# A decoder layer on eight cores: the weight sums' matmul moved ahead of the transposes of x, all loads issued by one queue with x first, and more filler matmuls in the self-attention output

## The chip, the cores and the metric

The kernel runs on the 8 cores of one Trainium2 chip. Every core does the same work on two of the sixteen sequences, and no core waits for another. The metric is the device time in microseconds (us) of the slowest core. TensorE is called PE here (PEld is its weight load), VectorE DVE, ScalarE ACT, GpSimd POOL and SyncE SP.

## The reference, cut to what matters

One decoder layer of dimension 256, with three blocks, each behind a layer norm and each added back to x:

```
x = x + attn(layernorm(x))      # 16 heads of 16, causal; "bitlinear" projections:
                                #   activations rounded to 8 bits by row,
                                #   weights to -1, 0, 1 with a threshold from mean(|w|) over ALL of w_qkv
x = x + xattn(layernorm(x), ctx)# 16 heads of 128, RMS norm on q and k, Wq Wk Wv Wo in float32
x = x + ffn(layernorm(x))       # base 256x256 + low-rank shared part + 2 of 6 low-rank experts
```

What matters for the change: the ternary q, k and v weights can't be made before the sum of the magnitudes of all three is known, so everything in the self-attention stands behind three loads, their sums and one matmul that adds the sums over the 128 partitions.

## The kernel before, in words

A core holds its 128 tokens (2 sequences of 64) on the 128 partitions. There is no scheduler: each engine has one hand-written list of instructions, tied to the others' by semaphores.

**Head.** SP issues `w_raw` (w_qkv, three loads of 256 KB), `ctxT_sb`, `Wk_sb`, `wp_raw`, `Wv_sb`, `g2_sb`, `Wo_sb`, `Wq_sb` and the feed-forward weights, in that order; ACT issues the load of `x_sb`. PE runs 14 filler matmuls on zeros (`warm`, L844). DVE makes the quantised x (`xq`, L595 to L623). ACT sums the magnitudes of `w_raw` (L389) and DVE a part of the third (L627, columns of `wsum`). PE transposes `xq` (L955), runs 6 fillers and then the sums' matmul (L961), whose result DVE reads as `wtot` (L632). From there follow thresholds (`below_at`), `minus` (L538) and the ternary weights (L553), the q, k and v matmuls (L971, L1013), scores (L1001), softmax, and the output.

**Fillers between waits.** The cross-attention's keys, values and the products of values with Wo don't depend on x. Their matmuls fill PE while the self-attention's DVE and ACT steps run: `keys(i)` (L855), `values(i)` (L867; one is 4 heads) and `value_outputs(hp)` (L892, read into `VWo`). Their results pass through three banks used in turn, in the order of the list `RING`; ACT reads them (`read`), and a fill may start when the fill three places ahead in the list has been read. Five more fills (`LATE`) use the banks `at[0]` and `at[1]` and are read by DVE (`late_read_out`, L588).

**Middle and tail.** Behind the output projection (L1063) come `x1`, `xc2`, its transposes (L1073), `queries(j)` (L903, j = 0 to 3, read by DVE into `qT`), the squares of keys on POOL (`keys_squared`, L351, `k_sq`) and their scaling (`keys_scaled`, L358), transposed keys (`keys_by_channel`, L876, read into `kgT`), sums of query squares (L912), cross scores in two halves of 8 heads (L922), exponentials on ACT (`cross_numerators`, L431, `Pb`), normalisation on DVE (`cross_probs`, L758), transposes (`probs_by_key`, L936) and `cross_output` (L944). The feed-forward block ends the program; 4 fillers stand there behind the base matmul (L1130).

Of the kernel before, what the change touches and what calls it, by code (L numbers as in the profile page):

```python
# [20 lines left out]
ALU = mybir.AluOpType  # L21
# [9 lines left out]
DIM = 256  # L31
# [17 lines left out]

WARM_UP = 14  # L50
WARM_SUMS = 6
WARM_TERNARY = 8
LN_EPS = 1e-5
RMS_EPS = 1e-5
QUANT_MIN = 1e-5
QMAX = 127.0
ROUND = 1.5 * 2.0**23
MASKED = -1e30
# [3 lines left out]
def decoder_block(nc, x, ctxT, w_selfT, w_projT, Wk, Wv, Wo, Wq, g2, ffn_w, ffn_low, ffn_bias, out):  # L62
    with ExitStack() as stack:
# [9 lines left out]
        def flat(t):  # L73
            return t.rearrange("p a b -> p (a b)")
# [163 lines left out]

        RING = "c0 c1 c2 c3 v0 v1 v2 v3 k0 k1 k2 k3 o0 o2 o5 p1 o7".split()

# [21 lines left out]
        def late_claim(pe, fill):  # L262
            n = LATE.index(fill)
            if n < 2:
                pe.wait_ge(qT_r, CHUNKS)
            else:
                pe.wait_ge(late_read, n - 1)
# [22 lines left out]
        def _(sp):  # L290
            half = HEADS * XD // 2

            def key_weights(i):
                sp.dma_start(Wk_sb[:, i * half:(i + 1) * half], Wk[:, i * half:(i + 1) * half]).then_inc(ld_wk[i], 16)

            for i in range(3):
                sp.dma_start(w_raw[:, i], w_selfT[i]).then_inc(ld_self[i], 16)
# [23 lines left out]
        def _(pool):  # L321
# [27 lines left out]
            def keys_squared(j):  # L349
                ring_is_read(pool, f"c{j}")  # L350
                pool.tensor_tensor(k_sq[:, chunk(j), :], k_tok[:, chunk(j), :], k_tok[:, chunk(j), :],  # L351
                                   ALU.mult).then_inc(k_sq_r, 1)

            def keys_scaled(j):

                pool.wait_ge(k_rms_r, j // 2 + 1)
                pool.wait_ge(k_sq_r, j + 1)
                pool.tensor_tensor(k_tok[:, chunk(j), :], k_tok[:, chunk(j), :], by_head(k_ss[:, 5, chunk(j)], CH, XD),  # L358
                                   ALU.mult).then_inc(k_scaled, 1)
# [4 lines left out]
            keys_squared(1)  # L364
            keys_squared(2)
            keys_scaled(0)
            keys_scaled(1)
            keys_squared(3)
            keys_scaled(2)
# [9 lines left out]
        def _(act):  # L379
            act.dma_start(x_sb[:], x).then_inc(ld_x, 16)  # L380
            act.preload_act_table_set("natural_log_exp_and_others")

            def weight_magnitudes(i):

                raw = (w_raw[:, 0], w_raw[:, 1], w_raw[:, 2, 0:1], wp_raw[:])[i]
                n = DIM if i == 2 else KT * DIM
                col = (0, 1, 2, 4)[i]
                act.wait_ge(ld_self[i] if i < 3 else ld_wproj, 16)
                act.activation(w_abs[:, i, 0:n], raw.rearrange("p k c -> p (k c)"), ACT.Abs,  # L389
                               accum_out=wsum[:, col:col + 1]).then_inc(wsum_r, 1)  # L390
# [96 lines left out]
            act.wait_ge(xc2_tp, 1)  # L487
            act.activation(flat(xc2T[:]), small[:, 0:KT * P], ACT.Copy).then_inc(xc2T_r, 1)
            keys_rms(1)
            read("v3")  # L490
            query_squares(0)
# [10 lines left out]
            query_rms(1)  # L502
            read("o0")
            cross_numerators(1, 0, 4)
            read("o2")
            cross_numerators(1, 4, HP)
# [18 lines left out]
        def _(dve):  # L525
# [58 lines left out]
            def late_read_out(fill):  # L584
# [41 lines left out]
            dve.wait_ge(ld_self[2], 16)  # L626
            dve.tensor_reduce(wsum[:, 3:4], w_raw[:, 2, 1, :], AX.X, ALU.add,  # L627
                              apply_absolute_value=True).then_inc(wsum_half_r, 1)
# [139 lines left out]
            cross_shift(0)  # L768
            query_read(3)
            query_mean_squares(1)  # L770
            query_rms(1)
            cross_largest(1)
            cross_shift(1)
            cross_probs(0)
            late_read_out("o1")
            late_read_out("p0")
# [62 lines left out]
        def _(pe):  # L839
# [110 lines left out]
            pe.wait_ge(warm_r, 1)  # L950
            warm(WARM_UP)
            pe.wait_ge(ident_b_r, 1)
            pe.wait_ge(xq_r, 1)
            for k in range(KT):
                last = pe.transpose(at[0][:].bitcast(BF16)[:, k * P:(k + 1) * P], xq[:, k * P:(k + 1) * P], ident_b[:])  # L955
            last.then_inc(xq_tp, 1)
            warm(WARM_SUMS)
            pe.wait_ge(ones_r, 1)
            pe.wait_ge(wsum_r, 3)
            pe.wait_ge(wsum_half_r, 1)  # L960
            pe.matmul(small[:, 0:4], ones[:], wsum[:, 0:4], start=True, stop=True).then_inc(wtot_mm, 1)  # L961
            warm(WARM_TERNARY, pair[0])
# [88 lines left out]
            keys(3)  # L1051
            values(0)


# [3 lines left out]
            last.then_inc(oq_tp, 1)  # L1058
            values(1, (0,))
            pe.wait_ge(oqT_r, 1)  # L1060
# [3 lines left out]
            last.then_inc(proj_mm, 1)  # L1064
            values(1, (1,))
            values(2)

# [6 lines left out]
            last.then_inc(xc2_tp, 1)  # L1074
            values(3, (0,))
            pe.wait_ge(x1_r, 1)
            pe.wait_ge(xc2T_r, 1)
            queries(0)
            values(3, (1,))
            keys_by_channel(0)  # L1080
# [7 lines left out]
            keys_by_channel(3)  # L1088
            value_outputs(0)
            query_squares(1)  # L1090
            cross_scores(1)
            value_outputs(1)
            probs_by_key(0)
            value_outputs(2)
            value_outputs(3)
# [35 lines left out]
            last.then_inc(base_mm, 1)  # L1131
            warm(4)

# [65 lines left out]
```

## Time and profile before

| | |
|---|---|
| median of 3 runs | 66.9 us (66.87 to 67.2) |
| the profiled execution's own time | 66.99 us |
| its span on the slowest core (core 3), first to last instruction | 65.2 us |
| spans of the eight cores | 64.1 to 65.2 us |
| what lies around the span | 66.99 - 65.2 = 1.8 us |
| busy on core 3 | PE 55.5, PEld 38.8, DVE 37.0, ACT 30.2, POOL 13.4 us |

The profile is of one execution. The time is that of the slowest core, and each core's span starts with its own first instruction, so a gain counts only where the core that ends last afterwards has it. Busy time isn't a bound here: PE's 55.5 us contain all fillers.

### The profile page before, as it was taken

How to read it: one execution, taken by the hardware profiler on the slowest of the kernel's cores; microseconds unless marked ns; L12 is line 12 of the kernel's file. 1: busy time of each engine (PE TensorE's matmuls, PEld its weight loads, DVE VectorE, ACT ScalarE, POOL GpSimd, SP SyncE). 2: the span in 40 equal slices, each digit the busy share in tenths (PEclk: the TensorE clock that was granted, in tenths of full speed). 3: DMA queues.
4: the chain of work that ended last, by engine and by line, in shares of the span. 5: the costliest groups of instructions: out<-in, count | busy, mean ns of one | idle time of the engine just before them, and what ended most of it. 6: DMA issues, size and time to landing. Idle time of an engine off the chain costs nothing.

```text
span 65.2 us, 1502 instructions; the slowest of 8 cores (64.1 to 65.2 us)
## 1 busy us (share of the span) xinstructions
PE 55.5 (85%) x568; PEld 38.8 (59%) x568; DVE 37.0 (57%) x115; ACT 30.2 (46%) x91; POOL 13.4 (21%) x37
## 2 busy tenths in 40 slices
PE   2999299879989965989999999894899999989730
PEld 1333053647757954979999998590665566438210
DVE  4008909984968989740893474039925403487540
ACT  2503920350797263650369659994675063034100
POOL 6880000000046920089019100000000000000400
PEclk9999999999999999999999999999999999999997
DMA  0498978988998999982000000000000000000002
GB/s 0 89 346 230 252 163 334 412 239 244 344 342 279 324 342 347 322 325 88 15 0 5 10 0 0 0 0 0 0 0 10 0 0 0 0 0 0 0 0 80
DMA packets 3302, 8.38 MB, mean 129 GB/s; under 512 B 496, under 2 KB 1120, under 8 KB 3296
## 3 DMA queue, kind: packets, MB, share of 16 engines
q1 hardware_dynamic: 3152, 8.17, 39.4%
q10 hardware_dynamic: 144, 0.13, 0.6%
q8 instruction: 4, 0.07, 0.4%
q14 instruction: 2, 0.02, 0.1%
HBM read 8.17 MB, written 0.13 MB: 127 GB/s over the span
## 4 chain that ended last, share of the span: by engine, by line
PE 49%; DVE 26%; ACT 9%; DMA 7%; issue 4%; DVEq 0%; ACTq 0%
PE bank L903 9%; PE bank L892 8%; DMA x_sb<-x 7%; PE bank L944 6%; ACT Pb L431 5%; PE bank L867 4%; PE bank L844 3%; PE bank L876 2%; PE bank L1001 2%; ACT kgT L410 2%; DVE wpT L553 2%; DVE minus L538 2%; PE bank L936 2%; PE bank L912 2%; PE bank L922 2%
## 5 line engine op out<-in xcount | busy, mean ns | idle before, releaser
L844 PE MATMUL bank<-warm_in 128*128 128x512 bf16 x39 | 11.9, 458 | 1.2 <-DVE warm_in L590 1.2
L844 PEld LDWEIGHTS bank<-warm_in 128*128 128x128 bf16 x39 | 4.3, 116 | 6.8 <-issue 3.7
L903 PE MATMUL bank<-xc2T,Wq_sb 128*128 128x128 f32 x64 | 7.9, 277 | 0.2 <-issue 0.2
L892 PE MATMUL bank<-Wo_sb,vT 128*64 128x256 f32 x64 | 7.9, 384 | 0.0
L351 POOL TENSOR_TENSOR k_sq<-k_tok 128x512 f32<-128x512 f32 x4 | 4.7, 1188 | 14.5 <-ACT k_tok L404 14.5
L903 PEld LDWEIGHTS bank<-xc2T,Wq_sb 128*128 128x128 f32 x64 | 7.5, 192 | 0.4 <-issue 0.3
L431 ACT ACTIVATE Pb<-bank,b_shift,q_ss 128x64 f32<-128x64 f32 x16 | 6.3, 403 | 0.9 <-DVE b_shift L750 0.9
L375 POOL TENSOR_TENSOR x2b<-x,bias_sb 128x256 f32<-128x256 f32 x1 | 0.7, 725 | 24.6 <-DVE gate L819 24.6
L358 POOL TENSOR_TENSOR k_tok<-k_tok,k_ss 128x512 f32<-128x512 f32 x4 | 4.1, 1040 | 7.8 <-DVE k_ss L532 7.8
L892 PEld LDWEIGHTS bank<-Wo_sb,vT 128*64 128x64 f32 x64 | 4.2, 137 | 2.2 <-issue 0.5
L588 DVE COPY VWo<-bank 128x512 f32<-128x512 f32 x4 | 2.7, 686 | 3.6 <-PE bank L892 3.6
L855 PE MATMUL bank<-Wk_sb,ctxT_sb 128*128 128x256 f32 x16 | 4.5, 398 | 0.0
L412 ACT ACTIVATE VWo<-bank 128x512 f32<-128x512 f32 x4 | 2.4, 592 | 4.5 <-PE bank L892 4.5
L867 PE MATMUL bank<-ctxT_sb,Wv_sb 128*128 128x128 f32 x32 | 4.4, 277 | 0.0
L570 DVE TENSOR_REDUCE k_ss<-k_sq 128x4 f32<-128x512 f32 x4 | 2.7, 678 | 2.5 <-POOL k_sq L351 2.5
L726 DVE COPY qT<-bank 128x512 f32<-128x512 f32 x4 | 2.8, 688 | 2.4 <-PE bank L903 2.4
L867 PEld LDWEIGHTS bank<-ctxT_sb,Wv_sb 128*128 128x128 f32 x32 | 4.0, 191 | 0.1
L944 PE MATMUL bank<-VWo,PTb 128*64 128x256 f32 x32 | 3.8, 382 | 0.0
L404 ACT ACTIVATE k_tok<-bank 128x512 f32<-128x512 f32 x4 | 2.4, 591 | 1.9 <-PE bank L855 1.9
L431 ACT ACTIVATION_READ_ACCUMULATOR Pb<-bank,b_shift,q_ss 128x1 f32 x16 | 3.2, 203 | 0.0
L410 ACT ACTIVATE kgT<-bank,g 128x512 f32<-128x512 f32 x4 | 2.7, 680 | 0.9 <-PE bank L876 0.9
L944 PEld LDWEIGHTS bank<-VWo,PTb 128*64 128x64 f32 x32 | 2.2, 137 | 1.4 <-DVE VWo L588 0.4
(180 smaller groups left out, 94.7 us busy)
## 6 DMA issues: line engine op xcount, KB each, us to landing
Wo_sb<-Wo SPq DMA_DIRECT2D x4, 512.0 KB, 15.3
Wq_sb<-Wq SPq DMA_DIRECT2D x4, 512.0 KB, 15.5
Wk_sb<-Wk SPq DMA_DIRECT2D x2, 512.0 KB, 9.1
Wv_sb<-Wv SPq DMA_DIRECT2D x2, 512.0 KB, 11.9
w_raw<-w_selfT SPq DMA_DIRECT2D x3, 256.0 KB, 5.0
ffn_sb<-ffn_w SPq DMA_DIRECT2D x1, 374.0 KB, 16.6
wp_raw<-w_projT SPq DMA_DIRECT2D x1, 256.0 KB, 9.7
bias_sb<-ffn_bias SPq DMA_DIRECT2D x1, 131.0 KB, 16.8
```

What stands on the lines that cost most here:

```text
L351: pool.tensor_tensor(k_sq[:, chunk(j), :], k_tok[:, chunk(j), :], k_tok[:, chunk(j), :], ALU.mult).then_inc(k_sq_r, 1)
L358: pool.tensor_tensor(k_tok[:, chunk(j), :], k_tok[:, chunk(j), :], by_head(k_ss[:, 5, chunk(j)], CH, XD), ALU.mult).then_inc(k_scaled, 1)
L410: act.activation(flat(kgT[:, chunk(i), :]), src, ACT.Identity, scale=g[:]).then_inc(ring_read, 1)
L431: last = act.activation(Pb[:, h, :], pair[t][:, (h - t * HP) * SEQ:(h - t * HP + 1) * SEQ], ACT.Exp, bias=b_shift[:, h:h + 1], scale=q_ss[ ...
L570: dve.tensor_reduce(k_ss[:, 0, chunk(i)], k_sq[:, chunk(i), :], AX.X, ALU.add).then_inc(k_ss_r, 1)
L726: dve.tensor_copy(flat(qT[:, chunk(j), :]), at[j % 2][:]).then_inc(qT_r, 1)
L844: pe.matmul(to[:], warm_in[:, 0:P], warm_in[:], start=True, stop=True)
L855: last = pe.matmul(ring_bank(f"c{i}")[:, to], ctxT_sb[:], Wk_sb[:, i * CH * XD:(i + 1) * CH * XD][:, to], start=True, stop=True)
L867: last = pe.matmul(ring_bank(f"v{i}")[:, q * P:(q + 1) * P], Wv_sb[:, h * XD:(h + 1) * XD], ctxT_sb[:], start=True, stop=True)
L892: last = pe.matmul(dst[halves[q], b * DIM:(b + 1) * DIM], vT[:, 2 * hp + q, halves[b]], Wo_sb[:, 2 * hp + q, :], start=True, stop=True)
L903: last = pe.matmul(at[j % 2][:, q * P:(q + 1) * P], Wq_sb[:, j, k, q * XD:(q + 1) * XD], xc2T[:, k, :], start=k == 0, stop=k == KT - 1)
L944: last = pe.matmul(small[halves[b], 0:DIM], PTb[:, hp, halves[b]], VWo[:, hp, b, :], start=hp == 0, stop=hp == HP - 1)
```

## The change

Five edits. The load of x moves from ACT's queue to the head of SP's. The sums' matmul goes ahead of the transposes of `xq`; the 6 fillers between them go, and 14 fillers ahead of both become 17; ACT's share of the third weight's columns falls from 256 to 160 and DVE's rises from 256 to 352 of 512. `values(1)` is moved whole ahead of the wait for `oq`, each later filler goes one place up, and `value_outputs(0)` stands ahead of `queries(0)`; with it `o0` moves ahead of the `k` fills in `RING`, and ACT reads `v3` and `o0` before it turns to the second half of the keys' RMS. POOL squares the last chunk of keys before it scales the first. On DVE the first half's normalisation and the read of `o1` go ahead of the second half's RMS. The 4 last fillers go.

```diff
-WARM_UP = 14
-WARM_SUMS = 6
+WARM_UP = 17
+ACT_SHARE = 160
-        RING = "c0 c1 c2 c3 v0 v1 v2 v3 k0 k1 k2 k3 o0 o2 o5 p1 o7".split()
+        RING = "c0 c1 c2 c3 v0 v1 v2 v3 o0 k0 k1 k2 k3 o2 o5 p1 o7".split()
-                pe.wait_ge(qT_r, CHUNKS)
+                pe.wait_ge(qT_r, CHUNKS - 1 + n)
+            sp.dma_start(x_sb[:], x).then_inc(ld_x, 16)
             for i in range(3):
                 sp.dma_start(w_raw[:, i], w_selfT[i]).then_inc(ld_self[i], 16)
...
             keys_squared(2)
+            keys_squared(3)
             keys_scaled(0)
             keys_scaled(1)
-            keys_squared(3)
...
-            act.dma_start(x_sb[:], x).then_inc(ld_x, 16)
...
+            read("v3")
+            read("o0")
             keys_rms(1)
-            read("v3")
...
-            read("o0")
+            read("o2")
             cross_numerators(1, 0, 4)
-            read("o2")
             cross_numerators(1, 4, HP)
...
             query_read(3)
+            late_read_out("o1")
             query_mean_squares(1)
+            cross_probs(0)
             query_rms(1)
             cross_largest(1)
             cross_shift(1)
-            cross_probs(0)
-            late_read_out("o1")
             late_read_out("p0")
...
             warm(WARM_UP)
+            pe.wait_ge(ones_r, 1)
+            pe.wait_ge(wsum_r, 3)
+            pe.wait_ge(wsum_half_r, 1)
+            pe.matmul(small[:, 0:4], ones[:], wsum[:, 0:4], start=True, stop=True).then_inc(wtot_mm, 1)
...
-            warm(WARM_SUMS)
...
             values(0)
+            values(1)
...
-            values(1, (0,))
+            values(2, (0,))
...
-            values(1, (1,))
-            values(2)
+            values(2, (1,))
+            values(3)
...
-            values(3, (0,))
+            value_outputs(0)
...
             queries(0)
-            values(3, (1,))
...
-            value_outputs(0)
+            value_outputs(1)
             query_squares(1)
             cross_scores(1)
-            value_outputs(1)
+            value_outputs(2)
             probs_by_key(0)
-            value_outputs(2)
             value_outputs(3)
...
-            warm(4)
```

PE at the head of the program (a sign marks what only one of the two has; the names in brackets are the semaphores waited for):

```order
 L844 MATMUL bank<-warm_in 128x512 [waits warm_r]
-L844 MATMUL bank<-warm_in 128x512 x13
-L955 MATMUL bank<-ident_b,xq 128x128 [waits xq_r,ident_b_r]
-L955 MATMUL bank<-ident_b,xq 128x128
-L844 MATMUL bank<-warm_in 128x512 x6
-L961 MATMUL bank<-wsum,ones 128x4 [waits wsum_half_r,wsum_r,ones_r]
+L844 MATMUL bank<-warm_in 128x512 x16
+L955 MATMUL bank<-wsum,ones 128x4 [waits wsum_half_r,wsum_r,ones_r]
+L959 MATMUL bank<-ident_b,xq 128x128 [waits xq_r,ident_b_r]
+L959 MATMUL bank<-ident_b,xq 128x128
 L844 MATMUL bank<-warm_in 128x512 x8
```

The sums' matmul (L961, now L955) has nothing but fillers ahead of it.

PE around the transposes of `oq`, the quantised self-attention output:

```order
 L867 MATMUL bank<-ctxT_sb,Wv_sb 128x128 [waits ring_read,ld_wv0]
 L867 MATMUL bank<-ctxT_sb,Wv_sb 128x128 x3
+L867 MATMUL bank<-ctxT_sb,Wv_sb 128x128 [waits ring_read,ld_wv0]
+L867 MATMUL bank<-ctxT_sb,Wv_sb 128x128 x3
 L1057 MATMUL bank<-ident_b,oq 128x128 [waits oq_r]
 L1057 MATMUL bank<-ident_b,oq 128x128
-L867 MATMUL bank<-ctxT_sb,Wv_sb 128x128 [waits ring_read,ld_wv0]
+L867 MATMUL bank<-ctxT_sb,Wv_sb 128x128 [waits ring_read,ld_wv1]
 L867 MATMUL bank<-ctxT_sb,Wv_sb 128x128
```

Four more matmuls of values (one row here is one matmul of the program, two passes on PE) stand ahead of the wait for `oq`.

DVE in the cross-attention, between the two halves of the heads:

```order
 L726 COPY qT<-bank 128x512
+L588 COPY VWo<-bank 128x512
 L730 TENSOR_SCALAR q_ss<-bank,b_eps 128x8
+L756 RECIPROCAL b_rs<-b_tot 128x8
+L758 TENSOR_TENSOR Pb<-Pb,b_rs 128x512
 L528 SCALAR_TENSOR_TENSOR q_ss<-q_ss 128x8
 L530 TENSOR_TENSOR q_ss<-q_ss 128x8
```

The normalisation of the first half (L756, L758) now stands ahead of the second half's RMS steps (L528 to L532), largest scores (L742) and shift (L750).

## Rows read from the trace of the kernel before

**Rows 1.** Spans and granted clock, the two cores named below

```profile
core 3: 65.2 us, clock 0.994
...
core 4: 65.0 us, clock 0.991
```

**Rows 2.** The chain that ended last, core 3: start us, us, what

```profile
8.37 1.29 PE bank L844 x6
...
28.04 0.45 PE bank L867 x4
...
38.26 0.69 ACT kgT L410
...
41.69 1.55 ACT Pb L431 x8
...
46.55 2.74 PE bank L892 x24
...
60.42 0.86 PE bank L844 x4
```

**Rows 3.** Timeline of core 3, the head: start us, us, engine, line, instruction

```profile
1.19 5.75 PE L844 MATMUL bank<-warm_in 128*128 128x512 bf16 x14 [1.19 <-DVE warm_in L590]
...
9.82 0.16 DVE L632 TENSOR_REDUCE wtot<-bank 128x1 f32<-128x4 f32 x1 [1.54 <-PE bank L961]
```

**Rows 4.** Timeline of core 4, the third weight's sums

```profile
7.73 0.42 ACT L389 ACTIVATE w_abs<-w_raw 128x256 bf16<-128x256 f32 x1 [0.23 <-DMA w_raw<-w_selfT]
7.74 0.42 DVE L627 TENSOR_REDUCE wsum<-w_raw 128x1 f32<-128x256 f32 x1
...
9.09 0.41 PEld L961 LDWEIGHTS bank<-wsum,ones 128*128 128x128 f32 x2
...
9.63 0.16 DVE L632 TENSOR_REDUCE wtot<-bank 128x1 f32<-128x4 f32 x1 [1.47 <-PE bank L961]
```

**Rows 5.** Timeline of core 3, SP's issues of the weights

```profile
0.74 1.31 SPq L297 DMA_DIRECT2D w_raw<-w_selfT  x3
```

**Rows 6.** Timeline of core 3, DVE, ACT, POOL and PE around the self-attention output

```profile
20.40 0.47 DVE L538 TENSOR_SCALAR minus<-wp_raw,below_at 128x512 bf16<-128x512 f32 x1
...
20.58 1.19 POOL L351 TENSOR_TENSOR k_sq<-k_tok 128x512 f32<-128x512 f32 x1 [0.57 <-ACT k_tok L404]
...
20.98 1.34 DVE L553 SCALAR_TENSOR_TENSOR wpT<-wp_raw,above_at,minus 128x512 bf16<-128x512 f32 x1
...
23.04 0.60 ACT L404 ACTIVATE k_tok<-bank 128x512 f32<-128x512 f32 x1 [1.52 <-PE bank L855]
...
24.41 0.35 DVE L697 TENSOR_SCALAR o_up<-o_sb,o_sc 128x256 f32<-128x256 f32 x1
...
25.15 0.28 PE L1057 MATMUL bank<-ident_b,oq 128*128 128x128 bf16 x2 [1.26 <-DVE oq L699]
...
30.03 1.04 POOL L351 TENSOR_TENSOR k_sq<-k_tok 128x512 f32<-128x512 f32 x1
```

**Rows 7.** Groups by line and shape: xcount, then busy us, mean ns of one

```profile
L570 DVE TENSOR_REDUCE k_ss<-k_sq 128x4 f32<-128x512 f32 x4 | 2.7, 678 | 2.5 <-POOL k_sq L351 2.5
...
L553 DVE SCALAR_TENSOR_TENSOR wqkT<-w_raw,above_at,minus 128x512 bf16<-128x512 f32 x2 | 1.5, 752 | 0.2
```

**Rows 8.** Timeline of core 3, between the two halves of the cross-attention

```profile
45.04 0.41 ACT L431 ACTIVATE Pb<-bank,b_shift,q_ss 128x64 f32<-128x64 f32 x1 [0.95 <-DVE b_shift L750]
...
45.15 0.69 DVE L758 TENSOR_TENSOR Pb<-Pb,b_rs 128x512 f32<-128x512 f32 x1
...
45.89 0.66 PE L936 MATMUL bank<-ident,Pb 128*128 128x128 f32 x4 [1.20 <-DVE Pb L758]
```

**Rows 9.** Timeline of core 3, the end

```profile
60.25 0.26 DVE L819 SCALAR_TENSOR_TENSOR gate<-place,ge 128x96 f32<-128x96 f32 x1
...
60.65 0.72 POOL L375 TENSOR_TENSOR x2b<-x,bias_sb 128x256 f32<-128x256 f32 x1 [24.61 <-DVE gate L819]
...
62.59 0.48 DVE L835 SCALAR_TENSOR_TENSOR y<-bank,c_rs,y_own 128x256 f32<-128x256 f32 x1 [0.40 <-PE bank L1138]
```

More of the change, by code:

```diff
@@ L379, in _ @@
         def _(act):
-            act.dma_start(x_sb[:], x).then_inc(ld_x, 16)
             act.preload_act_table_set("natural_log_exp_and_others")
             def weight_magnitudes(i):
-                raw = (w_raw[:, 0], w_raw[:, 1], w_raw[:, 2, 0:1], wp_raw[:])[i]
-                n = DIM if i == 2 else KT * DIM
+                raw = (w_raw[:, 0], w_raw[:, 1], w_raw[:, 2], wp_raw[:])[i]
+                n = ACT_SHARE if i == 2 else KT * DIM
                 col = (0, 1, 2, 4)[i]
                 act.wait_ge(ld_self[i] if i < 3 else ld_wproj, 16)
-                act.activation(w_abs[:, i, 0:n], raw.rearrange("p k c -> p (k c)"), ACT.Abs,
+                act.activation(w_abs[:, i, 0:n], raw.rearrange("p k c -> p (k c)")[:, 0:n], ACT.Abs,
                                accum_out=wsum[:, col:col + 1]).then_inc(wsum_r, 1)
@@ L626, in _ @@
             dve.wait_ge(ld_self[2], 16)
-            dve.tensor_reduce(wsum[:, 3:4], w_raw[:, 2, 1, :], AX.X, ALU.add,
+            dve.tensor_reduce(wsum[:, 3:4], flat(w_raw[:, 2])[:, ACT_SHARE:KT * DIM], AX.X, ALU.add,
                               apply_absolute_value=True).then_inc(wsum_half_r, 1)
@@ L956, in _ @@
             last.then_inc(xq_tp, 1)
-            warm(WARM_SUMS)
[L958 to L961, printed above, removed]
             warm(WARM_TERNARY, pair[0])
```

## The prediction

> **What bounds the kernel now.** I read the spans of the cores first. They differ by about a microsecond and show a granted clock above 0.99 [rows 1]. DVE's read of the weights' sum, `wtot`, starts at 9.82 us on core 3 and 9.63 us on core 4 [rows 3, 4]; what follows takes 65.2 - 9.82 = 55.38 us and 65.0 - 9.63 = 55.37 us. So cores differ only by when their loads arrive, and behind `wtot` there is one fixed sequence. It moves as a whole if `wtot` comes earlier, and shortens only where a link of its chain does.
>
> The chain of waits then gives the links. Its head holds six fillers, 1.29 us, ahead of the sums' matmul [rows 2], and DVE stands idle 1.54 us for that matmul [rows 3]. Next, PE is idle 1.26 us before the transposes of `oq` [rows 6]. Until 38.26 us PE sets the pace; from 38.26 to 43.24 us (41.69 + 1.55) ACT does, with reads and the first half's exponentials [rows 2]. PE is idle again for 1.20 us before the first transposes of `Pb` [rows 8]. Then PE is full: three value outputs, 2.74 us [rows 2], and what follows them. At the end four fillers, 0.86 us [rows 2], stand behind the base matmul although the gate is ready at 60.25 + 0.26 = 60.51 us [rows 9].
>
> **The head.** The sums' matmul will wait for the sums alone. On core 4 both engines start on the third weight only when its load lands, ACT by a wait put down to that DMA [rows 4], so it lands at about 7.70 us. DVE's reduction grows from 256 to 352 columns. It takes 0.42 us now; one of 512 columns took 0.678 us [rows 7]. In proportion, 0.52 us. ACT's share shrinks and its sum is done by then. From the start of the matmul's weight load to DVE's `wtot` is 9.63 - 9.09 = 0.54 us [rows 4], and I give 0.05 us to the signal. That makes `wtot` start at 7.74 + 0.52 + 0.05 + 0.54 = 8.85 us on core 4. On core 3 the six fillers' 1.29 us alone bring it from 9.82 to 8.53 us or earlier, so core 4 becomes the last. Against the 9.82 us that set the end before, the gain is 0.97 us.
>
> Two things can take from it. First, x now stands ahead of the weights in SP's queue. Three issues took 1.31 us [rows 5], so each weight load is issued 0.44 us later. The bytes ahead of the third weight's end are the same 896 KB as before. The delay of the landing lies between 0 (bytes set it) and 0.44 us (the issue sets it); it can't gain. I take 0.2 us, nearer to 0, because the third load was issued by 2.05 us (0.74 + 1.31) and lands over 5.5 us later, and so waits for bytes. The Trainium skill (DMA: Bandwidth & Descriptors, "Issuing engines are not separate DMA queues") says that DMAs of SP and ACT run on the same engines and a second issuer saves issue time only. By that rule the landing moves by 0 to 0.44 us too and x gains nothing from company it loses; nothing in the sum uses it.
>
> Second, the fillers. Fourteen took 5.75 us on core 3, 0.41 us each, and the later six 1.29 us, 0.215 us each [rows 2, 3]: TensorE's two levels, 1.2 and 2.4 GHz. Seventeen at 0.41 us would end at 1.19 + 6.98 = 8.17 us, just before the sums are ready at 8.31 us on core 4. So they hide behind the load. The head: 0.97 - 0.20 = **0.8 us** gained, bounds 0.5 and 1.0.
>
> **Self-attention output.** `values(1)` is two of the groups that cost 0.45 us [rows 2], 0.9 us, and fits the 1.26 us hole. The same matmuls leave the path behind it. But POOL now squares the last keys there. ACT's read of that chunk ends at 23.64 us, so POOL works from about 23.7 to 24.74 us (1.04 us alone) [rows 6], and `o_up`, a DVE instruction of the chain, is due at 24.41 us. Does POOL delay it? Two rows bear on this. `minus` took 0.47 us with POOL starting inside it. But `wpT`, started while POOL squared keys, took 1.34 us [rows 6] where its twin `wqkT` takes 0.752 us [rows 7]: 0.59 us more. `o_up` is in the second position, started inside a POOL instruction. If it waits to POOL's end, it costs 24.74 - 24.41 = 0.33 us; if not, nothing. I take **0.33 us**, by the row in the like position. The Trainium skill (SBUF — State Buffer, "Who interferes with whom") says the pair of ports that VectorE and GpSimd share is an exclusive lock for a whole instruction, held by whichever began first, and a one-input `tensor_scalar` in the two-port mode takes part. By that rule the cost is the same 0.33 us; by the `minus` row alone it would be 0, and the sum would be no worse off, as comes out below.
>
> **To 38.2 us.** PE's list: the old groups of 0.45 us on either side of `queries(0)` are replaced by `value_outputs(0)`, a third of 2.74 us, 0.91 us [rows 2]. That is the same work, but it fills the 0.2 us in which PE waited for `xc2T`. The sequence gains some 0.2 to 0.3 us and pays the 0.33 us. The third transposed-keys group therefore ends where it did, and ACT's part from 38.26 us is unmoved. POOL's earlier squares bring DVE's first read of `qT` over a microsecond forward, but PE, not DVE, sets this stage, so I cost that at nothing; its cover is PE's own list.
>
> **Cross-attention.** ACT is done with the first half's exponentials at 43.24 us [rows 2]. DVE's normalisation now follows at once, about 0.95 us with the reciprocal: `Pb` is ready at 44.2 us. PE has one value output between the second half's scores and the transposes, as before, and was done with it when its idle time began, at 45.89 - 1.20 = 44.69 us [rows 8]. So the transposes start there, after `Pb` is ready: 1.2 us. Behind them stand two value outputs instead of three: 0.91 us more. Of the 2.11 us about 0.1 is lost, because the second of the two needs the bank of `p0`, and DVE reads `p0` only after the second half's shift. **2.03 us** gained. What is queued behind the moved DVE work: the second half's RMS, largest scores and shift, hence ACT's second half. It began at 45.04 us [rows 8] and will begin at 45.65 us. But ACT's read of `o2` no longer splits it, so eight exponentials (3.12 us, twice 1.55) end at 48.8 us and the second `Pb` is ready at 49.75 us. PE, 2.03 us earlier, asks for it at 50.0 us. Cover: 0.25 us. Bounds: 2.36 us if `o_up` isn't delayed, and 1.2 us if this order frees only the 1.20 us of PE's idle time.
>
> **The end.** Without the 0.86 us of fillers the gate's transpose can start at about 60.6 us instead of 61.28 us (60.42 + 0.86). `y` then starts at 61.95 us instead of 62.59 us [rows 9]. POOL's `x2b` ends at 61.37 us in both, and `y_own` behind it at 61.9 us, which just covers. **0.65 us**, bounds 0.3 and 0.75.
>
> **Sum.** 0.8 + 2.03 + 0.65 = 3.48 us, with the delay of 0.33 us absorbed in the middle stage. The profiled execution took 66.99 us, so 63.5 us. The median of the runs, 66.9 us, lies 0.09 us lower, less than I can resolve.
>
> **The rivals.** (1) The forecast, 63.5 us; its own range is 63.0 to 64.1.
> (2) The loads eat the head's gain. With x ahead the third weight lands 0.8 to 1.0 us later than on any core now, not 0.2: the head gives nothing and the time is 66.99 - 2.68 = 64.3 us. For it: core 4's landing is already the last of all, so one late core is enough. Against it: the bytes ahead are the same.
> (3) The cross-attention's gain is cut. The cover of 0.25 us fails, or a bank is read late; only the value output taken out counts, 0.91 us. 66.99 - 0.8 - 0.91 - 0.65 = 64.6 us. For it: ACT and DVE already set the pace from 38.26 us. Against it: each instruction's due time above has its row.
> (4) Slower: the clock. If PE's clock falls to 1.2 GHz after the head's fillers, while PE waits for the weights, the following PE links of the chain up to 25 us, some 5 us at 2.4 GHz, take twice that: 63.5 + 5 = 68.5 us. It decides only if the low level lasts over about 3.5 us of such links. For it: six fillers are gone. Against it: PE was done with the old fillers at 1.19 + 5.75 = 6.94 us [rows 3], and the six from 8.37 us on ran at 0.215 us each [rows 2].
> (5) The change does nothing: each hole is refilled by another wait, 66.9 us.
>
> **Chances.** (1) 0.66, (2) 0.14, (3) 0.15, (4) 0.03, (5) 0.02. The measurement can tell about 0.5% from no change. Faster 0.95, same 0.02, slower 0.03. The range takes in both cuts and the best bounds: 66.99 - (1.0 + 2.36 + 0.75) = 62.9 and 66.99 - (0.5 + 1.2 + 0.3) = 65.0. I give 62.7 to 65.0 us.
>
> **What would show it.** `wtot` at about 8.85 to 9.05 us on the slowest core, with DVE's wait before the third weight's sum put down to its DMA. No PE idle over 0.3 us before the transposes of `oq`, and `o_up` or `oq` ending about 0.3 us late against `o_sb`. The first `Pb` transposes within 0.1 us of the value output ahead of them. ACT's eight exponentials of the second half without a break. `y` about 0.65 us nearer to the base matmul. What would make me wrong: third-weight landings past 8.3 us, a low clock behind the head, or PE waiting for the second `Pb`.

## The result, and the profile after

The changed kernel takes 63.59 us (median of 4 runs, 63.44 to 63.78), the kernel before 67.05 us beside it (4 runs, 66.87 to 67.38). The ratio is 0.948, with a 95% interval of 0.943 to 0.953. The forecast was 63.5 us, in 62.7 to 65.0 us.

By the medians that is 3.46 us less. The profiled execution, the slowest of the four, took 63.78 us, 3.21 us less than the 66.99 us of the one before; the terms below are held against this second difference. Again core 3 ended last:

```profile
core 3: 62.0 us, clock 0.992
```

Core 4, expected last, has 61.3 us.

The head on core 3, answering to [rows 3, 4] (timeline, columns as there):

```profile
1.19 6.38 PE L844 MATMUL bank<-warm_in 128*128 128x512 bf16 x17 [1.19 <-DVE warm_in L590]
...
3.12 0.43 DVE L595 BATCH_NORM_STATS2 a_st<-x_sb 128x6 f32<-128x256 f32 x1 [1.45 <-DMA x_sb<-x]
...
8.13 0.52 DVE L627 TENSOR_REDUCE wsum<-w_raw 128x1 f32<-128x352 f32 x1 [2.14 <-DMA w_raw<-w_selfT]
...
8.79 0.35 PE L955 MATMUL bank<-wsum,ones 128*128 128x4 f32 x2 [1.23 <-DVE wsum L627]
...
9.19 0.16 DVE L632 TENSOR_REDUCE wtot<-bank 128x1 f32<-128x4 f32 x1 [0.54 <-PE bank L955]
```

Read it from the bottom. `wtot` starts at 9.19 us instead of 9.82 us. DVE now waits 0.54 us for PE instead of 1.54 us, and ahead of that 2.14 us for the third weight's load. PE ended its fillers at 7.57 us and stood idle 1.23 us: the head is bound by a load. What follows `wtot` takes 62.0 - 9.19 = 52.81 us instead of 55.38 us, 2.57 us less.

Where these 2.57 us come from is seen in the chain of core 3 (start us, us, what), answering to [rows 2]:

```profile
2.10 6.01 DMA w_raw<-w_selfT
...
37.63 0.69 ACT kgT L410
...
43.20 0.87 PE bank L892 x8
44.06 0.59 PE bank L936 x4
44.65 2.02 PE bank L892 x16
...
53.51 0.44 DVE x L784 x2
```

The first row is the load that bounds the head. In the kernel before, the last row is

```profile
56.27 0.45 DVE x L784 x2
```

Each later start is to be counted from `wtot`. ACT's read of the transposed keys: 37.63 - 9.19 = 28.44 us, before 38.26 - 9.82 = 28.44 us; up to there nothing was gained. For the first transposes of `Pb` (L936) the two views differ: the chain's 44.06 us is the modelled end of the value output ahead of them, and the timeline, in which [rows 8] stand, starts them at 43.99 us. By the timeline they come 43.99 - 9.19 = 34.80 us behind `wtot`, before 45.89 - 9.82 = 36.07 us, 1.27 us less. In front of them stands one value output and no hole, behind them two value outputs instead of three. `x2` (L784) starts 53.51 - 9.19 = 44.32 us behind `wtot`, before 56.27 - 9.82 = 46.45 us. That is 2.13 us less for the whole stage: 1.27 us for the hole and 0.86 us, one value output.

The self-attention output on core 3, answering to [rows 6]:

```profile
23.09 1.04 POOL L352 TENSOR_TENSOR k_sq<-k_tok 128x512 f32<-128x512 f32 x1 [0.50 <-ACT k_tok L404]
23.80 0.49 DVE L697 TENSOR_SCALAR o_up<-o_sb,o_sc 128x256 f32<-128x256 f32 x1
24.32 0.29 DVE L699 TENSOR_SCALAR oq<-o_up 128x256 bf16<-128x256 f32 x1
...
24.67 0.29 PE L1057 MATMUL bank<-ident_b,oq 128*128 128x128 bf16 x2 [0.50 <-DVE oq L699]
```

`o_up` starts 0.71 us into POOL's instruction, which has 0.33 us to go, and takes 0.49 us where it took 0.35 us. PE's hole fell from 1.26 to 0.50 us.

Between the halves of the cross-attention, answering to [rows 8]:

```profile
43.99 0.66 PE L936 MATMUL bank<-ident,Pb 128*128 128x128 f32 x4
...
44.88 0.40 ACT L431 ACTIVATE Pb<-bank,b_shift,q_ss 128x64 f32<-128x64 f32 x1 [0.17 <-DVE b_shift L750]
...
48.35 0.69 DVE L758 TENSOR_TENSOR Pb<-Pb,b_rs 128x512 f32<-128x512 f32 x1
...
49.20 0.42 PEld L936 LDWEIGHTS bank<-ident,Pb 128*128 128x128 f32 x4 [0.39 <-DVE Pb L758]
```

The first row has no bracket: PE came to the transposes without a wait. ACT's second half starts 44.88 - 9.19 = 35.69 us behind `wtot`, before 35.22 us (45.04 - 9.82), and that delay just hides. The second `Pb` is ready at 49.04 us, and PE takes it at 49.20 us. The bracket names `Pb`, but the value output ahead explains this start as well: it began at 48.24 us, 0.96 us before the transposes, and the one ahead of the first transposes began at 43.03 us, also 0.96 us before them, with its `Pb` ready 0.42 us early.

The end, answering to [rows 9]:

```profile
57.49 0.26 DVE L819 SCALAR_TENSOR_TENSOR gate<-place,ge 128x96 f32<-128x96 f32 x1
...
57.90 0.29 PE L1133 MATMUL bank<-ident,gate 128*112 128x128 f32 x1 [0.23 <-DVE gate L819]
58.30 0.29 DVE L826 TENSOR_TENSOR hwT<-bank,hT 112x128 f32<-112x128 f32 x1 [0.28 <-PE bank L1133]
...
59.38 0.48 DVE L835 SCALAR_TENSOR_TENSOR y<-bank,c_rs,y_own 128x256 f32<-128x256 f32 x1 [0.16 <-PE bank L1135]
```

From the gate's start to `y` takes 1.89 us; before, 62.59 - 60.25 = 2.34 us [rows 9]. That is 0.45 us less.

### The profile page after: what moved, and what is told of

Its sections match the earlier page's. It is cut to its first block, busy times and chain, and to the rows that moved or that the text cites. A ratio compares the mean times of both kernels' runs of the same rounds, so it can differ in the third digit from the quotient of the medians.

```text
span 62.0 us, 1488 instructions; the slowest of 8 cores (61.0 to 62.0 us)
## 1 busy us (share of the span) xinstructions
PE 54.2 (87%) x561; PEld 37.9 (61%) x561; DVE 38.2 (62%) x115; ACT 30.6 (49%) x91; POOL 13.4 (22%) x37
## 3 DMA queue, kind: packets, MB, share of 16 engines
HBM read 8.17 MB, written 0.13 MB: 134 GB/s over the span
## 4 chain that ended last, share of the span: by engine, by line
PE 49%; DVE 23%; DMA 10%; ACT 8%; issue 4%; SPq 2%; DVEq 0%; ACTq 0%
PE bank L892 11%; DMA w_raw<-w_selfT 10%; PE bank L903 9%; PE bank L944 6%; PE bank L912 3%; PE bank L922 3%; PE bank L867 3%; ACT Pb L431 3%; PE bank L876 2%; PE bank L1000 2%; ACT kgT L410 2%; DVE wpT L553 2%; DVE minus L538 2%; PE bank L936 2%; PE bank L1027 1%
## 5 line engine op out<-in xcount | busy, mean ns | idle before, releaser
L844 PE MATMUL bank<-warm_in 128*128 128x512 bf16 x32 | 10.1, 475 | 1.2 <-DVE warm_in L590 1.2
L352 POOL TENSOR_TENSOR k_sq<-k_tok 128x512 f32<-128x512 f32 x4 | 4.7, 1189 | 14.4 <-ACT k_tok L404 14.4
L844 PEld LDWEIGHTS bank<-warm_in 128*128 128x128 bf16 x32 | 3.6, 118 | 6.3 <-issue 3.7
L418 ACT ACTIVATE q_sq<-qT 128x512 f32<-128x512 f32 x4 | 2.5, 627 | 3.2 <-DVE qT L726 3.2
```

Source lines behind the costliest of these rows:

```text
L844: pe.matmul(to[:], warm_in[:, 0:P], warm_in[:], start=True, stop=True)
```

## The experiments

All ratios are against the kernel before, run on the same chip as the experiment (67.25 us beside the first four, 67.22 us beside the others), with 95% intervals. The kernel after has 0.948 by its own comparison, so kernels up to about 0.005 apart aren't told apart by the medians.

### One part at a time, from the kernel before

**1. The sums' matmul first**, x left on ACT's queue (17 fillers and the shares of 160 and 352 columns too):

```
             warm(WARM_UP)
+            pe.matmul(small[:, 0:4], ones[:], wsum[:, 0:4], start=True, stop=True).then_inc(wtot_mm, 1)
...
-            warm(WARM_SUMS)
-            pe.matmul(small[:, 0:4], ones[:], wsum[:, 0:4], start=True, stop=True).then_inc(wtot_mm, 1)
```

> The kernel before with only the head's order changed: the sums' matmul ahead of the transposes, no fillers between, 17 fillers ahead, DVE taking 352 columns; x stays on ACT's queue. Theory (the six fillers were on the path, and then x's arrival plus DVE's steps or the third weight's landing sets the start of wtot): wtot starts near 9.0 us on the slowest core instead of 9.8, about 66.2 us, ratio 0.988. Rival (the gain needs x ahead in the queue, since DVE reaches the third weight's sum only after x's steps): ratio above 0.995.

It took 66.39 us, ratio 0.990 (0.985 to 0.994). The core that ended last was core 6 (timeline):

```profile
5.45 0.43 DVE L595 BATCH_NORM_STATS2 a_st<-x_sb 128x6 f32<-128x256 f32 x1 [3.78 <-DMA x_sb<-x]
...
8.21 0.51 DVE L627 TENSOR_REDUCE wsum<-w_raw 128x1 f32<-128x352 f32 x1
```

The sum has no bracket: DVE came to it straight from its work on x, which landed at 5.45 us. So x, not a weight, held this core. The gain is the one expected, though `wtot` came at 9.26 us there, 0.26 us later than expected.

**2. x first**, everything else as before:

```
+            sp.dma_start(x_sb[:], x).then_inc(ld_x, 16)
-            act.dma_start(x_sb[:], x).then_inc(ld_x, 16)
```

> The kernel before with only x's load moved to the head of SP's queue. Theory (x lands about 2 us earlier, so the transposes and the six fillers run while the third weight is still on its way, and wtot waits only for the landing): most of the head's gain by this edit alone, wtot at about 9.2 us, 0.5 to 0.7 us less, ratio 0.990 to 0.993. Rival (the queue makes no difference, the weights land last either way and the fillers still stand behind xq): ratio 0.998 to 1.002; if the later issue costs, wtot would be up to 0.4 us later, ratio 1.006.

It took 66.19 us, ratio 0.986 (0.982 to 0.990). On core 0, which ended last:

```profile
2.92 0.43 DVE L595 BATCH_NORM_STATS2 a_st<-x_sb 128x6 f32<-128x256 f32 x1 [1.25 <-DMA x_sb<-x]
...
6.06 1.46 PE L844 MATMUL bank<-warm_in 128*128 128x512 bf16 x6
...
8.06 0.42 DVE L627 TENSOR_REDUCE wsum<-w_raw 128x1 f32<-128x256 f32 x1 [2.25 <-DMA w_raw<-w_selfT]
```

Since `xq` is ready early, the six fillers are over at 7.52 us, ahead of the third weight. The gain, some 0.95 us by the ratio, is above the 0.5 to 0.7 us expected. Each edit alone takes the fillers off the path: the two substitute for each other. What the new place of the sums' matmul adds once x is first, no run tests: the kernel after was not run with that edit alone undone, nor were the 17 fillers or the shares of 160 and 352 columns tried apart from it.

**3. The middle alone**, the kernel after with head and end as before:

```
-            sp.dma_start(x_sb[:], x).then_inc(ld_x, 16)
+            act.dma_start(x_sb[:], x).then_inc(ld_x, 16)
...
+            warm(WARM_SUMS)
...
             last.then_inc(base_mm, 1)
+            warm(4)
```

> The changed kernel with head and end as before: only the fillers' order, the ring, POOL's, ACT's and DVE's orders. Theory: 2.0 us less behind an unchanged wtot, about 65.0 us, ratio 0.970. Rival (only the value output taken from behind the first transposes counts): 0.9 us, ratio 0.986.

It took 65.05 us, ratio 0.969 (0.965 to 0.974), as expected. In its profile `wtot` starts at 9.79 us on core 3 and `x2` at 54.11 us, so 44.32 us lie between them as in the kernel after, and 2.13 us less than before. `y` starts 2.34 us behind the gate, as before.

**4. No last fillers**, alone:

```
-            warm(4)
```

> The kernel before without the four fillers behind the base matmul. Forecast of the prediction: 0.65 us, ratio 0.990. Theory after the changed kernel's trace (the transpose of the gate starts from an idle PE and takes 0.40 us to hwT instead of 0.22): 0.45 us, ratio 0.993. Rival (the fillers were hidden): 1.000.

It took 66.57 us (10 runs), ratio 0.992 (0.989 to 0.995), by the medians 0.5 us. The interval holds both 0.45 and 0.65 us. Its profile decides between them (core 5):

```profile
60.16 0.26 DVE L819 SCALAR_TENSOR_TENSOR gate<-place,ge 128x96 f32<-128x96 f32 x1
...
62.05 0.48 DVE L835 SCALAR_TENSOR_TENSOR y<-bank,c_rs,y_own 128x256 f32<-128x256 f32 x1 [0.17 <-PE bank L1137]
```

From the gate to `y` 1.89 us instead of 2.34 us: 0.45 us.

The parts add up: 0.0105 for the head's order (0.014 for x first), 0.031 for the middle and 0.008 for the end are 0.049 to 0.053, and the whole change has 0.052.

### One part undone, from the kernel after

**5. POOL's order back:**

```
-            keys_squared(3)
             keys_scaled(0)
             keys_scaled(1)
+            keys_squared(3)
```

> The changed kernel with POOL's order as before: the last keys are squared after the first two scalings. Theory (POOL's work beside o_up costs the chain 0.15 us, and the middle stage absorbs it because PE sets the pace there): o_up back at 0.35 us; but DVE reaches its first read of qT over a microsecond later, which PE's list hides as long as the keys' scaling is in time; within 0.2 us of the changed kernel, 63.4 to 63.8 us. Rival (POOL's early squares are what lets the second scaling be in time): k_tok late for the third transposed keys, 0.3 us or more slower than the changed kernel.

It took 63.63 us, ratio 0.947 (0.943 to 0.950), as the kernel after. On core 6, which ended last and where `wtot` starts at 9.25 us:

```profile
23.85 0.35 DVE L697 TENSOR_SCALAR o_up<-o_sb,o_sc 128x256 f32<-128x256 f32 x1
24.24 0.29 DVE L699 TENSOR_SCALAR oq<-o_up 128x256 bf16<-128x256 f32 x1
...
24.59 0.28 PE L1057 MATMUL bank<-ident_b,oq 128*128 128x128 bf16 x2 [0.37 <-DVE oq L699]
```

With POOL idle, `o_up` takes 0.35 us again, and `oq` starts 14.99 us behind `wtot` instead of 15.13 us. These 0.14 us don't reach the end: `y` starts at 59.46 us, 50.21 us behind `wtot`, and in the kernel after 59.38 - 9.19 = 50.19 us. Where they go is seen at the third group of queries, which may overwrite its bank only when DVE has read the first group out of it (`queries(2)` waits for `qT_r`, L900). PE's weight loads for the second and third group, with DVE's first read between them:

```profile
30.64 1.86 PEld L903 LDWEIGHTS bank<-xc2T,Wq_sb 128*128 128x128 f32 x16
...
32.21 0.69 DVE L726 COPY qT<-bank 128x512 f32<-128x512 f32 x1
...
33.02 1.86 PEld L903 LDWEIGHTS bank<-xc2T,Wq_sb 128*128 128x128 f32 x16
```

and in the kernel after, where DVE had read the first group by 31.34 us:

```profile
30.71 1.87 PEld L903 LDWEIGHTS bank<-xc2T,Wq_sb 128*128 128x128 f32 x16
...
32.94 1.86 PEld L903 LDWEIGHTS bank<-xc2T,Wq_sb 128*128 128x128 f32 x16
```

Behind `wtot` the second group starts at 21.39 us here and at 21.52 us there, still 0.13 us ahead; the third at 23.77 and 23.75 us. DVE's late read has taken the lead back. So POOL's new order costs 0.14 us at `o_up` and saves as much at this read, and the two cancel. The time is the one expected; that PE's list hides the late read, as was expected too, isn't so.

**6. DVE's order back** (`cross_probs(0)` behind `cross_shift(1)`):

```
-            cross_probs(0)
             query_rms(1)
             cross_largest(1)
             cross_shift(1)
+            cross_probs(0)
```

> The changed kernel with DVE's normalisation of the first half again behind the second half's shift. Theory (the first transposes of Pb are released by this order, and this is where 1.2 us of the middle's gain is): the first transposes 1.2 us later, PE idle there again, 64.6 to 64.8 us. Rival (the value output moved ahead fills that hole, so only the 0.9 us count): within 0.3 us of the changed kernel, since the second half's exponentials start 0.5 us earlier.

It took 64.79 us, ratio 0.964 (0.961 to 0.968). On core 5, among the last, with `wtot` at 8.49 us:

```profile
43.82 0.69 DVE L758 TENSOR_TENSOR Pb<-Pb,b_rs 128x512 f32<-128x512 f32 x1
...
44.56 0.66 PE L936 MATMUL bank<-ident,Pb 128*128 128x128 f32 x4 [1.20 <-DVE Pb L758]
```

The hole of 1.20 us is back as it was in [rows 8]. The transposes start 44.56 - 8.49 = 36.07 us behind `wtot`, as in the kernel before, and `y`, at 59.95 us, 51.46 us behind it, 1.27 us more than in the kernel after. So this one order on DVE is worth 1.27 us of the middle. The rest, 0.86 us, is by the traces the value output taken out from behind the transposes; no run undoes that alone.

**7. x back on ACT's queue:**

```
-            sp.dma_start(x_sb[:], x).then_inc(ld_x, 16)
+            act.dma_start(x_sb[:], x).then_inc(ld_x, 16)
```

> The changed kernel with x's load issued by ACT again. Theory (x at the head of SP's queue costs the third weight up to 0.44 us and gives x 1.6 to 2 us, which only core 3 needs): the third weight lands some 0.3 us earlier in the median of the cores, x lands 1.5 to 2 us later; wtot on the slowest core within 0.2 us of the changed kernel, 63.4 to 63.9 us. Rival (x ahead is what the head's gain rests on): 0.5 us or more slower.

It took 63.81 us, ratio 0.949 (0.945 to 0.952), not told apart from the kernel after. Core 3 ended last with a span of 62.1 us; x had landed there at 5.52 us and the third weight's sum started at 8.27 us behind DVE's work on x. On that core neither ACT (at 8.01 us) nor DVE waited for the third weight, so where it landed isn't seen there, only that it was earlier than 8.01 us. Once the sums' matmul stands first, x first is worth about 0.1 us by the ratios, which is less than they can tell.

**8. The second weight's load issued by ACT** (x and the first and third weight by SP):

```
-            for i in range(3):
+            for i in (0, 2):
                 sp.dma_start(w_raw[:, i], w_selfT[i]).then_inc(ld_self[i], 16)
...
+            act.dma_start(w_raw[:, 1], w_selfT[1]).then_inc(ld_self[1], 16)
```

> The changed kernel with the second weight's load issued by ACT, so that the third is SP's third issue instead of its fourth, 0.4 us earlier. If the issue sets the landing, the third weight lands 0.3 to 0.4 us earlier and the time is 63.2 us; if the bytes set it, nothing changes, 63.5 to 63.7 us.

It took 63.46 us, ratio 0.945 (0.941 to 0.949), which lies between the two forecasts and excludes neither. The trace is on the side of the bytes: on the last core, core 6, the third weight's sum started at 8.30 us, by a wait for the load, though SP had issued that load at 1.64 us instead of 2.10 us. The median of that start over the cores is 7.0 us, and 7.2 to 7.5 us in the five profiles with the loads of the kernel after (that kernel, experiments 5, 6, 9 and 10); but in experiment 11, with the same loads as here, it is 7.4 us.

**9. One filler back at the end:**

```
             last.then_inc(base_mm, 1)
+            warm(1)
```

> The kernel after with one filler behind the base matmul. In the profile of the kernel after, the gate is ready at 57.75 us, its transpose starts at 57.90 us from an idle PE (idle 0.23 us), and DVE takes the result at 58.30 us: 0.40 us from start to reader; in the kernel before, behind fillers, the matmul started at 61.12 us and the reader at 61.50 us, 0.38 us. Theory: the 0.55 us from gate to hwT is signal and matmul latency, not the price of an idle PE; the filler (0.215 us, 57.66 to 57.88 us) lies inside the wait and changes nothing: gate to hwT 0.55 us again or up to 0.1 us more, time equal to the kernel after, ratio to before 0.946 to 0.950. Rival: the idle start costs about 0.15 us, gate to hwT falls to 0.40 us, ratio 0.943 to 0.946.

It took 63.47 us, ratio 0.947 (0.944 to 0.951). On core 7, which ended last:

```profile
57.03 0.26 DVE L819 SCALAR_TENSOR_TENSOR gate<-place,ge 128x96 f32<-128x96 f32 x1
...
57.44 0.29 PE L1134 MATMUL bank<-ident,gate 128*112 128x128 f32 x1
57.84 0.29 DVE L826 TENSOR_TENSOR hwT<-bank,hT 112x128 f32<-112x128 f32 x1 [0.28 <-PE bank L1134]
```

From the gate's start to `hwT` 0.81 us, as in the kernel after (58.30 - 57.49). The 0.23 us for which PE idled there cost nothing; the rival fell.

**10. Six fillers at the head instead of 17:**

```
-WARM_UP = 17
+WARM_UP = 6
```

> The kernel after with 6 fillers at the head instead of 17: PE then stands idle from about 3.7 us to the sums' matmul at about 8.8 us. Theory: the 17 fillers buy the higher of TensorE's two levels for the work right behind the sums. Without 11 of them the eight fillers and the first ternary matmuls behind wtot run at 0.43 us each, the q, k, v matmuls of the self-attention too, and what follows wtot takes 0.5 to 3 us more than 52.8 us: ratio to before 0.957 to 0.99. Rival: the clock comes back in the fillers behind the sums' matmul, before any matmul of the chain, and nothing changes: ratio 0.946 to 0.952, what follows wtot 52.8 us.

It took 65.78 us, ratio 0.981 (0.978 to 0.985): 2.2 us slower than the kernel after. First the granted clock, in tenths, by fortieths of the span; the slices here are 1.6 us. It is from the profile's page of this kernel, on core 4:

```profile
PEclk9999855559999999999999999999999999999995
```

The same row of the kernel after shows 9 up to its last slice:

```profile
PEclk9999999999999999999999999999999999999996
```

And what stood in the low stretch, from PE's timeline of core 4:

```profile
7.97 0.56 PE L955 MATMUL bank<-wsum,ones 128*128 128x4 f32 x2 [4.04 <-DVE wsum L627]
...
8.55 3.62 PE L844 MATMUL bank<-warm_in 128*128 128x512 bf16 x8
11.97 1.06 PE L970 MATMUL bank<-xqT,wqkT 128*128 128x128 bf16 x8
```

PE stood idle 4.04 us, the granted clock fell to 0.50 (1.2 of 2.4 GHz) until 14.4 us, and the eight fillers behind the sums' matmul took 3.62 us, where the kernel after, with 1.23 us of idling, has

```profile
9.12 1.89 PE L844 MATMUL bank<-warm_in 128*128 128x512 bf16 x8
```

`wtot` starts at 8.57 us on core 4, so the first ternary matmul (11.97 us) stands 3.40 us behind it. In the kernel after it is 11.12 - 9.19 = 1.93 us. That is 1.47 us lost before the first q, k matmul, and the eight fillers themselves are the wait: the first ternary weights were ready at 10.35 us. Another 0.87 us goes in the matmuls up to the scores (L1000, 7.01 us behind `wtot` instead of 4.67 us). Nothing gives it back: `y` starts 61.11 - 8.57 = 52.54 us behind `wtot`, 2.35 us more than in the kernel after.

Not all cores lost as much. On core 1 the clock was back sooner (timeline of PE):

```profile
8.88 3.16 PE L844 MATMUL bank<-warm_in 128*128 128x512 bf16 x8
11.88 0.61 PE L970 MATMUL bank<-xqT,wqkT 128*128 128x128 bf16 x8
```

There `y` comes only 0.90 us later than in the kernel after (59.99 - 8.90 = 51.09 us). The time is set by the cores on which the low level lasts longest. The record of the granted clock doesn't show the low level each time: core 7's reads 1.00 throughout, yet its eight fillers took the same 3.62 us as core 4's, and the head's first fillers ran at 0.41 us each in the kernel after under a row of nines. How long a matmul of one shape takes is the surer sign.

**11. The second weight on ACT's queue and one last filler together**, the combination that might have beaten the kernel after:

```
+            act.dma_start(w_raw[:, 1], w_selfT[1]).then_inc(ld_self[1], 16)
...
             last.then_inc(base_mm, 1)
+            warm(1)
```

> The kernel after with the second weight's load issued by ACT and with one filler behind the base matmul. Theory: neither is on a path that a median can show; ratio to before 0.944 to 0.950, as the kernel after. Rival: both small gains are real and add up, 0.2 to 0.35 us, ratio 0.942 to 0.945.

It took 63.58 us, ratio 0.947 (0.945 to 0.950): no gain. Core 0 ended last:

```profile
7.07 0.63 ACT L390 ACTIVATE w_abs<-w_raw 128x512 bf16<-128x512 f32 x1 [1.33 <-DMA w_raw<-w_selfT]
...
7.40 0.52 DVE L628 TENSOR_REDUCE wsum<-w_raw 128x1 f32<-128x352 f32 x1 [0.18 <-DMA w_raw<-w_selfT]
...
8.31 0.32 ACT L390 ACTIVATE w_abs<-w_raw 128x160 bf16<-128x160 f32 x1
...
9.22 0.16 DVE L633 TENSOR_REDUCE wtot<-bank 128x1 f32<-128x4 f32 x1 [1.29 <-PE bank L956]
```

Here the third weight was there at 7.40 us, but the first came late: ACT waited for it until 7.07 us, found the second one there at 7.70 us, and came to its part of the third only at 8.31 us. In the kernel after ACT starts on the first weight at 4.50 to 5.68 us. SP issues it at 1.16 us in both; what is new is that ACT's load of the second one runs beside it. The wait changed its place and kept its size.

## Why the prediction was right, and where it missed

The time and the sign came out, 63.59 us against 63.5 us, and so did the mechanism of each gain. That the sum of 3.48 us meets the medians' 3.46 us so closely is in part luck: the end was put 0.2 us too high, the middle 0.1 us too low, and the head scatters by more than either from run to run. Against the profiled execution the terms are:

| | predicted | profile | difference |
|---|---|---|---|
| head | 0.8 | 0.63 | -0.17 |
| middle | 2.03 | 2.13 | +0.10 |
| end | 0.65 | 0.45 | -0.20 |
| sum | 3.48 | 3.21 | -0.27 |

**The head: right mechanism, a bound too narrow, the wrong core.** The steps behind the landing were right: from the start of DVE's sum to `wtot` 1.06 us, predicted 1.11 us (8.85 - 7.74), with 0.52 us for 352 columns as worked out in proportion. `wtot` itself, due at 8.85 to 9.05 us on the slowest core, came at 9.19 us: 7.70 + 0.20 = 7.90 us was predicted for the last landing and 8.1 us measured, on core 3 and not on core 4. The step that failed treats a core's landing as its own property and lets it move by 0 to 0.44 us. Before the change ACT began its part of the third weight on core 3 without a wait:

```profile
7.61 0.40 ACT L389 ACTIVATE w_abs<-w_raw 128x256 bf16<-128x256 f32 x1
```

So the weight had landed there by 7.61 us, and after the change it landed at least 0.5 us later; on core 4, where DVE had started on it at 7.74 us, it now starts at 7.44 us. Over the eight profiles with x ahead of the weights (the kernel after, experiments 2, 5, 6 and 8 to 11) the last core to start this sum, each time by a wait for the load, was core 7 three times, core 6 twice, cores 0, 3 and 4 once each, at 7.47 to 8.30 us. The four kernels with the head of the kernel after (that one, experiments 5, 6 and 9) have `wtot` at 9.19, 9.25, 8.53 and 8.72 us on their last core to reach it. So the spread of the landings, not the 0.44 us of issue, sets this term; the missing 0.17 us lies within it and doesn't show that 0.8 us was wrong in the mean. The medians' 3.46 us less 2.13 and 0.45 us would leave 0.88 us for the head. In the last experiment the late load was another one, the first weight.

**"The bytes set it, not the issue" is supported, not settled.** An issue 0.46 us earlier (experiment 8) left the last core's landing at 8.3 us. For x on ACT's queue the traces can't tell, since on the last core DVE's work on x hides the landing (experiments 1 and 7). The Trainium skill (DMA: Bandwidth & Descriptors, "Issuing engines are not separate DMA queues") has the DMAs of all issuers interleave on the same engines and a second issuer save issue time only; experiment 8 agrees, since x, issued at 0.74 us as in the kernel after, was used at 3.69 to 4.58 us with ACT's load beside it and at 2.75 to 3.34 us without. The sentence that x gains nothing from company it loses was wrong: in the kernel before DVE started on x at 4.02 to 5.11 us. The sum didn't use that gain, and once the sums' matmul stands ahead of x's transposes, experiment 7 finds next to none of it in the time.

**The fillers.** "They hide behind the load" held on core 3 (ended 7.57 us, predicted 8.17 us, since the last ones ran at the higher level). The prediction priced the falling clock, rival (4), at 5 us. Experiment 10 made it happen in another place, ahead of the sums' matmul: 2.2 us. The factor of two was right, the length of the path that it covers was not: on core 4 the clock was back at 14.4 us.

**Self-attention output and the way to 38.2 us: the times right, two prices wrong.** Counted from `wtot`, POOL was to start at 13.88 us and started at 13.90 us; `o_up` was due at 14.59 us and came at 14.61 us. But it lost 0.14 us and not 0.33 us. Experiment 5 shows that POOL is the cause (0.35 us without it). The Trainium skill (SBUF — State Buffer, "Who interferes with whom") has the later one block until the other's instruction is over; by that rule `o_up` would have ended at 23.09 + 1.04 + 0.35 = 24.48 us, an estimate, and it ended at 24.29 us. The trace doesn't agree: neither the full wait nor none. The end recorded for POOL isn't at fault: in experiment 5 the same instruction ends at 29.47 + 1.04 = 30.51 us, and DVE, which waits for it, starts at 30.55 us. The `wpT` row, which I took as the like position, was no measure for it; there POOL's instruction was stretched too (1.48 us instead of 1.04 us), while beside `o_up` it kept its 1.04 us.

The delay was to be paid out of 0.2 to 0.3 us that PE's list gains up to the transposed keys. That list gained 0.15 us: the output projection (L1063) starts 25.43 - 9.19 = 16.24 us behind `wtot` instead of 25.91 - 9.82 = 16.09 us, and `kgT` stands at 28.44 us in both. So cost and gain cancel as forecast, each at about half of its size, and that they cancel to the hundredth is luck. It isn't slack that absorbs a delay: in the chain of the kernel after PE works from this projection to `kgT` without a hole. The forecast that DVE's earlier read of `qT` is worth nothing was wrong as well, by the 0.13 us of experiment 5.

My check "no PE idle over 0.3 us before the transposes of `oq`" failed, and it contradicted my own numbers: a hole of 1.26 us, filled with 0.9 us and lengthened by 0.33 us, leaves 0.69 us. Measured: 0.50 us = 1.26 - 0.90 + 0.14. That this hole is worth nothing isn't shown; no run filled it.

**Cross-attention: the mechanism right, the cover thinner than forecast.** The hole's 1.2 us came as 1.27 us (experiment 6 shows what from), the value output's 0.91 us as 0.86 us, and the 0.1 us that I took off for the bank of `p0` wasn't lost. ACT's second half was 0.47 us late, 0.61 us predicted (45.65 - 45.04). The cover for the second `Pb` was to be 0.25 us and is used up: 0.16 us lie between its end and PE's transposes, and a signal alone takes 0.15 us at the gate (57.75 to 57.90 us). PE wasn't held yet: from the start of the value output to the transposes it takes 0.96 us, and 0.97 us in experiment 6, where `Pb` was ready 1.7 us ahead. Any further gain on PE ahead of this point would, by these numbers, become a wait for ACT; no run tried it. The forecast for rival (3), in which only the value output counts, was 64.6 us; experiment 6, in which the hole is back, has 64.79 us.

**The end: mis-sized.** I let the gate's transpose follow the end of the fillers in the chain, 60.42 + 0.86 = 61.28 us [rows 2], and took "about 60.6 us" as its new start. But that 61.28 us is a modelled end, where the chain hands over; the timeline has this matmul's start before it:

```profile
61.12 0.27 PE L1136 MATMUL bank<-ident,gate 128*112 128x128 f32 x1
```

The true new start is the gate's end plus 0.15 us of signal, as in the profile after (57.90 - 57.75), so 60.51 + 0.15 = 60.66 us, and the gain is 61.12 - 60.66 = 0.46 us. Old and new start were read from two views with different conventions. Experiment 9 rules out the other explanation, that the matmul is slower here from a PE that has idled.

## What to carry to other kernels

Take a fixed reference point that all cores share (here `wtot`), and hold every later instruction's distance to it against the kernel before: this separates the scatter of the loads from the change, and shows at once which stages gain (28.44 and 28.44 us: nothing; 34.80 and 36.07 us: 1.27 us). Take both starts from the same view. An unchanged distance can also hide a cost and a gain of one size, as 0.15 us here. Where an engine serves two halves of one computation, do what the bottleneck waits for first; that order on DVE alone was worth 1.27 us here, and the 0.47 us by which it delayed the other half just stayed hidden. Fillers are kept or dropped by what they cover: at the head 11 of them are worth 2.2 us although they compute nothing, and 1.47 us of that falls on eight more fillers that then stand on the chain behind them (no run left those out); at the end 4 of them cost 0.45 us.

## What the runs showed of the hardware

The first loads of eight cores scatter: in one execution the third weight's sum on DVE starts at 6.66 us on core 7 and at 8.13 us on core 3, each by a wait for the load. Which core is last changes from run to run, and issuing the third weight 0.46 us earlier didn't bring the last landing forward. A load issued at the same moment lands later when another engine's load runs beside it: x was used at 3.69 to 4.58 us instead of 2.75 to 3.34 us. An instruction on DVE that starts inside one of POOL's can be slowed by less than what is left of the latter: 0.14 us of 0.33 us. And the lower level of TensorE's clock, after an idle stretch of 4.04 us, lasted until 14.4 us on core 4, through 3.62 us of fillers and the first matmuls of the chain, while on core 1 it was over before 11.9 us; idle stretches of 1.23 us left the higher level in place.
